# Side work of an attention step cut into pieces between score products, and 71 expert tiles for 72

## The chip, the cores and the metric

One core of one Trainium2 chip runs one program. The time is the device time in microseconds (us) of one execution; lower is better. TensorE (PE) does the matrix products, ScalarE (ACT) activations and copies, VectorE (DVE) element work and reductions, GpSimd (POOL) small chains and most large DMAs, SyncE (SP) the other DMAs.

## The reference, cut to what matters

Input: 16 sequences of 512 tokens of 256 float32 features, 16 heads of 16. There are two residual blocks.

```python
x = x + layernorm(attn(layernorm(x)))
x = x + layernorm(moe(layernorm(x)))
# attn(x): xn = layernorm(x) * gamma + beta; qkv = xn @ W_qkv.T + b_qkv
#   per head: softmax(q @ k.T / 4) @ v; then out = x + ctx @ W_out.T + b_out
# moe(x): softmax router over 8 experts, the best two chosen, weights a softmax of the two
#   probabilities; expert: (silu(x @ G) * (x @ U)) @ D, F = 512
```

## The kernel before

The program runs in order: preparation of the weights, attention with the routing of each token, `route` (expert weights split into two fp16 parts, the map from tiles to experts), `experts`, `finish`.

**Attention** has one pass of the loop (`iterations`, `body(b)`) per sequence, software-pipelined: in pass `b`, work of the sequences `b + 2` (load, first norm `stats1`, `y`, `z`), `b + 1` (`zt` transposes of z, `qk` and `v` projections, maxima), `b` (exponentials and context), `b - 1` (`cx`, `cn` transposes of the context, `out` projection, `lna`, second residual), `b - 2` (`xn2`, `xt`, router logits `lg`) and `b - 3` (routing, `ct`) lies side by side. A pass has 16 steps `s` of 4 slots `r`, written here (s, r). In each slot PE issues one product `sm` (scores, query by key, 512 columns), whose row maxima DVE takes (`a_mx`), and one product `stp` (scores transposed), whose exponential ACT takes (`a_probs`). `sm` and `stp` have two PSUM banks each, so PE can be two slots ahead of DVE and ACT: it waits on `max_done` and `exp_done` of two slots ago. In slot 1 of each step PE also issues four context products on 32 columns of the array each (`cacc`). So each engine's stream is one fixed order, and everything else of attention is placed into it by hand:

- `USES` lists PE's side work: (step, kind, number, lag). All of it stands in slot 3 (`TURN["pe"]`), after that slot's two score products, several kinds one behind the other. Each piece writes one of three PSUM banks (`misc`), handed out in turn by the order of the list; `bank_for` waits until the previous user of the bank has been copied out.
- `extras` on ACT and on DVE lists the copies out of those banks, and the norms. ACT's stand in slot 1, DVE's in slots 1, 2 and 3 by their place in the step's list; `ctx` (context out of its bank) in slot 3. A projection is split into a high and a low part: ACT writes the high part from the bank (`a_qk_hi`), DVE the low (`a_qk_lo`), and the bank is then free.
- `BY_TILE` work has four tiles; of these `stats1`, `stats3` and `lna` (`SPREAD`) put one tile in each slot, while `y`, `stats4` and `xn2` put all four in one slot, as ACT does with `z`.

`split3` is six products of full width: two halves of the contraction, each hi*hi, hi*lo, lo*hi. One `qk` projection is 6 products of 512 columns, `v` and `out` are 12 of 256 (two token halves). Four `qk`, two `v` and two `out` are made per sequence.

The q and k of two head groups go from `a_qk_hi`, `a_qk_lo` to DRAM (`qk_d`, 12 writes by SP) and back in another layout (`q_st`, `k_st`), then the maxima go the same way (`mt_d`, then `q_st`). SP's order in a pass is: maxima rows 1, `stack(b, 3)`, write q0/k0 of `b + 1`, `stack(b + 1, 0)`, maxima rows 2, `stack(b + 1, 1)`, maxima rows 3, write q1/k1, `stack(b + 1, 2)`, maxima rows 0. Group 0 of sequence `b + 1`, written after the DVE copies of steps 3 and 4, is first read by `sm` at (8, 0). In the same pass POOL stores `xn_d` after DVE's `xn_lo` (step 3), then loads `a_xp` and `a_yp` for the second residual, 512 KB each, and adds a bias to `a_yp` (L530), on which DVE's `out` copy waits.

**Experts**: tiles of 256 routed tokens. 16,384 token-expert pairs are 64 full tiles, and up to 7 more are needed since each expert's last tile may be partly filled. `tiles_of` rounds 71 up to a multiple of 8, to 72. Every tile is computed, filled or not.

## Time and profile before

| what | us |
|---|---|
| median of 3 runs | 2162.01 |
| lowest, highest | 2149.11, 2164.16 |
| profiled execution, its own time | 2148.18 |
| its span | 2146.6 |

The profile is of one execution; its time is 1.6 us more than its span and 13.8 us less than the median. In a window row the columns are: the stretch in us from the span's start, its length, then the busy time of PE, PEld (weight loads), DVE, ACT and POOL with the number of instructions in brackets, then the granted clock of TensorE (1.00 is 2.4 GHz, 0.50 is 1.2 GHz), the mean busy share of the DMA engines, and GB/s. In a timeline row they are: start, duration, engine, line, operation, tiles, shape, how many in a row, and in brackets the idle time before it and what ended it. "SPq" is a DMA issued by SyncE. Instructions that follow one another overlap in their durations, so their spacing is read from their starts.

### The profile page before, as it was taken

The numbers are of one execution on the slowest core, as the hardware profiler recorded it, in microseconds if no ns is written. First come the engines' busy times: TensorE is split into PE (matmuls) and PEld (weight loads), VectorE is DVE, ScalarE is ACT, GpSimd is POOL, SyncE is SP. The second block draws the span as 40 slices with busy tenths as digits, with TensorE's granted clock in tenths as the row PEclk, the third lists the DMA queues.
The fourth block names the chain that finished last, engine by engine and source line by source line (L and its number), as shares of the span: only waits on it lengthen the run. The fifth ranks groups of instructions, "written<-read, shape, count | busy, mean of one in ns | idle before, by whom it ended". The sixth has DMA issues, their size and how long they took to land. (4 is left out here: it accounts for less than half of the span.)

```text
span 2146.6 us, 40794 instructions
## 1 busy us (share of the span) xinstructions
PE 1728.2 (81%) x11479; PEld 1081.3 (50%) x11479; DVE 1358.1 (63%) x2849; ACT 1049.1 (49%) x1882; POOL 867.0 (40%) x1107
## 2 busy tenths in 40 slices
PE   2678888888988989998998888301999999999940
PEld 1333344444444444444444443301888888888840
DVE  5567877888888788888788875335333333333328
ACT  1145456556565656655666655123444444444425
POOL 3001111334323324433333333531566666666648
PEclk9588798999899899989889997555999999999975
DMA  5445545445455455454645531136598667666748
GB/s 163 124 115 174 185 118 129 135 116 159 105 138 150 106 135 150 123 140 115 156 107 129 149 96 51 50 100 171 88 169 166 122 102 100 104 98 105 104 81 273
DMA packets 249117, 273.78 MB, mean 128 GB/s; under 512 B 123168, under 2 KB 186784, under 8 KB 248864
## 3 DMA queue, kind: packets, MB, share of 16 engines
q1 hardware_dynamic: 178096, 154.92, 30.4%
q0 software_dynamic: 45424, 87.85, 19.8%
q10 hardware_dynamic: 25472, 29.36, 4.3%
q8 instruction: 76, 1.25, 0.3%
q14 instruction: 49, 0.40, 0.1%
HBM read 138.98 MB, written 114.16 MB: 118 GB/s over the span
## 5 line engine op out<-in xcount | busy, mean ns | idle before, releaser
L774 ACT ACTIVATE a_probs<-stp 128x512 f32<-128x512 f32 x1024 | 573.5, 598 | 513.9 <-PE stp L682 509.8
L954 DVE TENSOR_REDUCE a_mx<-sm 128x1 f32<-128x512 f32 x1024 | 680.4, 683 | 214.2 <-PE sm L674 212.0
L674 PE MATMUL sm<-k_st,q_st 48*128 48x512 f32 x1024 | 473.0, 515 | 119.5 <-DVE a_mx L954 81.9
L682 PE MATMUL stp<-q_st,k_st 50*128 50x512 f32 x1024 | 462.9, 514 | 25.3 <-DMA q_st<-mt_d 22.9
L674 PEld LDWEIGHTS sm<-k_st,q_st 48*128 48x128 f32 x1024 | 189.1, 204 | 490.5 <-DVE a_mx L954 306.9
L652 PE MATMUL cacc<-a_probs,v_aug 128*32 128x512 f32 x2048 | 310.3, 681 | 1.3 <-ACT a_probs L774 1.2
L1356 DVE SCALAR_TENSOR_TENSOR e_h<-ps_u,u_scale,e_sg 128x512 f32<-128x512 f32 x144 | 108.1, 751 | 305.4 <-PE ps_u L1274 305.4
L1244 POOL DMA_INDIRECT sum_d<-e_yw,e_pair x144 | 230.3, 1599 | 172.2 <-ACT e_yw L1330 144.2
L1272 PE MATMUL ps_g<-e_x_t,we_hi 128*128 128x256 f16 x576 | 157.6, 274 | 63.8 <-DMA e_x_t<-e_xg 63.5
L682 PEld LDWEIGHTS stp<-q_st,k_st 50*128 50x128 f32 x1024 | 184.7, 202 | 42.9 <-issue 18.2
L1319 ACT ACTIVATE e_sg<-ps_g,g_scale 128x512 f32<-128x512 f32 x144 | 99.0, 687 | 189.9 <-PE ps_g L1274 186.1
L465 POOL TENSOR_SCALAR a_rs<-a_st 128x4 f32<-128x4 f32 x48 | 11.0, 229 | 431.5 <-DVE a_st L791 431.5
L1233 POOL DMA_INDIRECT e_xg<-xn_d,e_pair x144 | 143.1, 994 | 97.5 <-DMA e_pair<-table_d 53.9
L1273 PE MATMUL ps_g<-e_x_t,we_hi 128*128 128x256 f16 x576 | 157.6, 274 | 0.0
L1274 PE MATMUL ps_g<-e_x_t,we_lo 128*128 128x256 f16 x576 | 157.6, 274 | 0.0
L1285 PE MATMUL ps_y<-we_hi,e_h_t 128*128 x576 | 157.0, 273 | 0.7 <-DVE e_h_t L1361 0.7
L1272 PE MATMUL ps_u<-e_x_t,we_hi 128*128 128x256 f16 x576 | 157.4, 273 | 0.0
L1273 PE MATMUL ps_u<-e_x_t,we_hi 128*128 128x256 f16 x576 | 157.4, 273 | 0.0
L1274 PE MATMUL ps_u<-e_x_t,we_lo 128*128 128x256 f16 x576 | 157.3, 273 | 0.0
L1287 PE MATMUL ps_y<-we_lo,e_h_t 128*128 x576 | 157.0, 273 | 0.0
L1286 PE MATMUL ps_y<-we_hi,e_h_t 128*128 x576 | 157.0, 273 | 0.0
L506 POOL DMA_INDIRECT table_d<-pay,a_row_i x128 | 126.6, 989 | 47.7 <-issue 34.1
(206 smaller groups left out, 2996.1 us busy)
## 6 DMA issues: line engine op xcount, KB each, us to landing
qk_d<-a_qk_hi SPq DMA_DIRECT2D x256, 128.0 KB, 2.4
q_st<-qk_d SPq DMA_DIRECT2D x128, 192.0 KB, 3.4
k_st<-qk_d SPq DMA_DIRECT2D x128, 192.0 KB, 4.3
qk_d<-a_qk_lo SPq DMA_DIRECT2D x128, 128.0 KB, 3.9
y_d<-a_y POOLq DMA_DIRECT2D x16, 512.0 KB, 4.7
a_xp<-in_L_attn_hidden_states POOLq DMA_DIRECT2D x16, 512.0 KB, 8.2
a_yp<-y_d POOLq DMA_DIRECT2D x16, 512.0 KB, 9.2
sum_d<-zeros SPq DMA_DIRECT2D x16, 512.0 KB, 4.1
```

The costliest lines, as they stand in the source:

```text
L652: last = te.matmul(cacc[32 * h:32 * h + 32, :], v_aug[:, jq, HG * gq + h, :], probs[:, jq % 2, h, :], start=(jq == 0), stop=(jq == 3), ski ...
L674: te.matmul(sm[r % 2][:], q_st[at:at + KR, ga, slot, t * P:(t + 1) * P], k_st[at:at + KR, ga, slot, :], start=True, stop=True).then_inc(sm ...
L682: te.matmul(stp[r % 2][:], k_st[at:at + KM, g, r // 2, j * P:(j + 1) * P], q_st[at:at + KM, g, r // 2, :], start=True, stop=True).then_inc ...
L774: sc.activation(probs[:, j % 2, r, :], stp[r % 2][:], ACT.Exp, scale=HD ** -0.5).then_inc(exp_done, 1)
L954: ve.reduce_max(mx[:, ga % 2, row:row + 1], sm[r % 2][:], AX_X).then_inc(max_done[r % 2], 1)
L1244: pool.indirect_dma_start(sum_d, bass.IndirectOffsetOnAxis(ap=pair[:, k, s, 2:3], axis=0), yw[:, k % 4, s, :], None, compute_op=ALU.add).t ...
L1272: te.matmul(out, weight("hi", e, at, P), x_hi, start=(c == 0), stop=False)
L1273: te.matmul(out, weight("hi", e, at, P), x_lo, start=False, stop=False)
L1274: last = te.matmul(out, weight("lo", e, at, P), x_hi, start=False, stop=(c == 1))
L1285: te.matmul(out, hh_, weight("hi", e, at, 256), start=(c == 0), stop=False)
L1286: te.matmul(out, hl_, weight("hi", e, at, 256), start=False, stop=False)
L1287: last = te.matmul(out, hh_, weight("lo", e, at, 256), start=False, stop=(c == 3))
```

## The change

**Attention.** `USES` gets a fifth field, the slots of the pieces. A `qk` or `out` projection is issued in two pieces, in slots 0 and 2 (for `qk` by half of the contraction, so that the first piece needs only the first half of z; for `out` by token half). `v` is issued in slots 2 and 3, and the second `v` moves from step 0 of the next pass to step 15. The router logits `lg` are issued in slots 0 and 3. Transposes stand singly in slots 0, 2 or 3; the maxima's (`mt`) stand one slot earlier. ACT's and DVE's copies move to match, one per slot: `qk` 1 is finished on DVE at (4, 0) in place of (4, 1), `xn_lo` at (3, 3) in place of (3, 2), `out` at (7, 0) and (8, 0) in place of (7, 1) and (8, 1). `y`, `stats4`, `xn2` on DVE and `z` on ACT put one tile into each slot. The number of products, copies and DMAs per pass is the same, and so is which of the three banks follows which in turn, save for the new order of the list.

**Experts.** `tiles_of` gives 71. The loops take a last group of 7; the table of pairs is 1/40 shorter.

```diff
-def split3(pe, out, stat_hi, stat_lo, mov_hi, mov_lo):
+def split3(pe, out, stat_hi, stat_lo, mov_hi, mov_lo, chunks=(0, 1)):
 
 
     n = len(stat_hi)
-    for c in range(n):
+    for c in chunks:
         pe.matmul(out, stat_hi[c], mov_hi[c], start=(c == 0), stop=False)
         pe.matmul(out, stat_hi[c], mov_lo[c], start=False, stop=False)
         last = pe.matmul(out, stat_lo[c], mov_hi[c], start=False, stop=(c == n - 1))
...
 USES = [
-    (0, "mt", 1, 0), (0, "v", 1, 0), (0, "zt", 0, 1),
-    (1, "cx", 3, -1), (1, "zt", 1, 1),
-    (2, "qk", 0, 1),
-    (3, "qk", 1, 1), (3, "cn", 0, -1),
-    (4, "mt", 2, 0), (4, "cn", 1, -1),
-    (5, "cx", 0, 0), (5, "xt", 0, -2),
-    (6, "out", 0, -1),
-    (7, "out", 1, -1),
-    (8, "mt", 3, 0), (8, "xt", 1, -2),
-    (9, "cx", 1, 0),
-    (10, "qk", 2, 1),
-    (11, "qk", 3, 1),
-    (12, "mt", 0, 1), (12, "lg", 0, -2),
-    (13, "cx", 2, 0), (13, "ct", 0, -3),
-    (14, "v", 0, 1),
+    (0, "mt", 1, 0, (2,)), (0, "zt", 0, 1, (3,)),
+    (1, "zt", 1, 1, (0,)), (1, "cx", 3, -1, (2,)),
+    (2, "qk", 0, 1, (0, 2)),
+    (3, "qk", 1, 1, (0, 2)), (3, "cn", 0, -1, (3,)),
+    (4, "cn", 1, -1, (0,)), (4, "mt", 2, 0, (2,)),
+    (5, "xt", 0, -2, (0,)), (5, "cx", 0, 0, (2,)),
+    (6, "out", 0, -1, (0, 2)),
+    (7, "out", 1, -1, (0, 2)),
+    (8, "xt", 1, -2, (0,)), (8, "mt", 3, 0, (2,)),
+    (9, "cx", 1, 0, (2,)),
+    (10, "qk", 2, 1, (0, 2)),
+    (11, "qk", 3, 1, (0, 2)),
+    (12, "lg", 0, -2, (0, 3)), (12, "mt", 0, 1, (2,)),
+    (13, "ct", 0, -3, (0,)), (13, "cx", 2, 0, (2,)),
+    (14, "v", 0, 1, (2, 3)),
+    (15, "v", 1, 1, (2, 3)),
 ]
...
-BY_TILE = ("stats1", "stats3", "stats4", "y", "lna", "xn2")
-SPREAD = ("stats1", "stats3", "lna")
...
-TURN = {"pe": (3, 3, 3), "act": (1, 1, 1), "dve": (1, 2, 3)}
-
-
-def turn_of(engine, kind, n):
-
-    return 3 if kind == "ctx" else TURN[engine][n]
-
-
-BANK = {(kind, i): n % NB for n, (_, kind, i, _) in enumerate(USES)}
+BANK = {(kind, i): n % NB for n, (_, kind, i, _, _) in enumerate(USES)}
...
-                def use(b, kind, i, d):
-
-                    bank = bank_for(b, kind, i)
+                def use(b, kind, i, d, piece, pieces):
+
+                    bank = bank_for(b, kind, i) if piece == 0 else misc[BANK[kind, i]]
                     if kind == "zt":
                         wait(pe, z_done, 4 * (d + 1))
                         last = turn(bank, z, i)
                     elif kind == "qk":
-                        wait(pe, free["zt"], 2 * (d + 1))
+                        wait(pe, free["zt"], 2 * d + piece + 1)
                         col = (i % 2) * 256 + (i // 2) * P
                         last = split3(te, bank[:], [W["wq_hi"][:, c, col:col + P] for c in range(2)],
                                       [W["wq_lo"][:, c, col:col + P] for c in range(2)],
-                                      [z_hi[:, c, :] for c in range(2)], [z_lo[:, c, :] for c in range(2)])
+                                      [z_hi[:, c, :] for c in range(2)], [z_lo[:, c, :] for c in range(2)], (piece,))
                     elif kind == "v":
-                        wait(pe, free["zt"], 2 * (d + 1))
-                        for half in range(2):
-                            tk = slice((2 * i + half) * P, (2 * i + half + 1) * P)
-                            last = split3(te, bank[:, half * 256:(half + 1) * 256],
-                                          [z_hi[:, c, tk] for c in range(2)], [z_lo[:, c, tk] for c in range(2)],
-                                          [W["wq_hi"][:, c, 512:768] for c in range(2)],
-                                          [W["wq_lo"][:, c, 512:768] for c in range(2)])
+                        if piece == 0:
+                            wait(pe, free["zt"], 2 * (d + 1))
+                        tk = slice((2 * i + piece) * P, (2 * i + piece + 1) * P)
+                        last = split3(te, bank[:, piece * 256:(piece + 1) * 256],
+                                      [z_hi[:, c, tk] for c in range(2)], [z_lo[:, c, tk] for c in range(2)],
+                                      [W["wq_hi"][:, c, 512:768] for c in range(2)],
+                                      [W["wq_lo"][:, c, 512:768] for c in range(2)])
...
                     elif kind == "out":
-                        wait(pe, free["cn"], 2 * (d + 1))
-                        for half in range(2):
-                            tk = slice((2 * i + half) * P, (2 * i + half + 1) * P)
...
                     elif kind == "lg":
-                        wait(pe, free["xt"], 2 * (d + 1))
-                        for t in range(4):
+                        if piece == 0:
+                            wait(pe, free["xt"], 2 * (d + 1))
+                        for t in range(2 * piece, 2 * piece + 2):
                             for c in range(2):
...
-                    last.then_inc(full[kind], 1)
+                    if piece == pieces - 1:
+                        last.then_inc(full[kind], 1)
...
                 def beside(b, s, r):
-                    uses = [u for u in USES if u[0] == s]
-                    for n, (_, kind, i, lag) in enumerate(uses):
-                        if r == turn_of("pe", kind, n) and there(b, lag):
-                            use(b, kind, i, b + lag)
+                    for at, kind, i, lag, slots in USES:
+                        if at == s and r in slots and there(b, lag):
+                            use(b, kind, i, b + lag, slots.index(r), len(slots))
 
...
                     elif kind == "z":
-                        wait(act, y_done, 4 * (d + 1))
-                        wait(act, rstd[1], 6 * (d + 1))
-                        wait(act, full["zt"], 2 * d)
-                        for t in range(4):
-                            sc.activation(z[:, t, :], y[:, t, :], ACT.Copy, scale=r2[:, t:t + 1]).then_inc(z_done, 1)
+                        if t == 0:
+                            wait(act, rstd[1], 6 * (d + 1))
+                            wait(act, full["zt"], 2 * d)
+                        wait(act, y_done, 4 * d + t + 1)
+                        sc.activation(z[:, t, :], y[:, t, :], ACT.Copy, scale=r2[:, t:t + 1]).then_inc(z_done, 1)
...
                 extras = {
-                    0: [("v", 0, 0), ("probs", 0, -3), ("ctx", 3, -1)], 1: [("v", 1, 0), ("zt", 0, 1)],
-                    2: [("zt", 1, 1), ("xn_hi", 0, -2)], 3: [("qk", 0, 1)], 4: [("qk", 1, 1), ("cn", 0, -1), ("ctx", 0, 0)],
-                    5: [("cn", 1, -1)],
-                    6: [("xt", 0, -2)], 8: [("ctx", 1, 0)], 9: [("xt", 1, -2)], 10: [("less", 0, -3)], 11: [("qk", 2, 1)],
-                    12: [("qk", 3, 1), ("ctx", 2, 0)], 13: [("lg", 0, -2)], 14: [("ct", 0, -3), ("z", 0, 2)],
+                    (0, 0): ("probs", 0, -3), (0, 2): ("v", 1, 0), (0, 3): ("ctx", 3, -1),
+                    (1, 0): ("zt", 0, 1), (1, 2): ("zt", 1, 1), (2, 2): ("xn_hi", 0, -2),
+                    (3, 0): ("qk", 0, 1), (3, 3): ("qk", 1, 1),
+                    (4, 0): ("cn", 0, -1), (4, 2): ("cn", 1, -1), (4, 3): ("ctx", 0, 0), (5, 3): ("xt", 0, -2),
+                    (8, 3): ("ctx", 1, 0), (9, 0): ("xt", 1, -2), (10, 1): ("less", 0, -3), (10, 3): ("qk", 2, 1),
+                    (11, 3): ("qk", 3, 1), (12, 3): ("ctx", 2, 0), (13, 0): ("lg", 0, -2), (14, 0): ("ct", 0, -3),
+                    (15, 1): ("v", 0, 1),
                 }
+                spread = {14: ("z", 0, 2)}
...
-                            for n, (kind, i, lag) in enumerate(extras.get(s, [])):
-                                if r == turn_of("act", kind, n):
-                                    extra(b, kind, i, lag)
+                            if (s, r) in extras:
+                                extra(b, *extras[s, r])
+                            if s in spread:
+                                extra(b, *spread[s], r)
...
                 extras = {
-                    0: [("xn2", 0, -2)], 1: [("mt", 1, 0), ("zt", 0, 1)], 2: [("cx", 3, -1), ("zt", 1, 1)],
-                    3: [("qk", 0, 1), ("xn_lo", 0, -2)], 4: [("qk", 1, 1), ("cn", 0, -1)],
-                    5: [("mt", 2, 0), ("cn", 1, -1)], 6: [("cx", 0, 0)],
-                    7: [("out", 0, -1), ("stats1", 0, 2)], 8: [("out", 1, -1)], 9: [("mt", 3, 0), ("stats3", 0, -1)],
-                    10: [("cx", 1, 0)], 11: [("qk", 2, 1), ("lna", 0, -1)], 12: [("qk", 3, 1), ("y", 0, 2)],
-                    13: [("mt", 0, 1), ("stats4", 0, -1)], 14: [("cx", 2, 0)],
+                    (1, 0): ("mt", 1, 0), (1, 1): ("zt", 0, 1), (1, 3): ("zt", 1, 1), (2, 0): ("cx", 3, -1),
+                    (3, 1): ("qk", 0, 1), (3, 3): ("xn_lo", 0, -2), (4, 0): ("qk", 1, 1), (4, 2): ("cn", 0, -1),
+                    (5, 0): ("cn", 1, -1), (5, 1): ("mt", 2, 0), (6, 0): ("cx", 0, 0),
+                    (7, 0): ("out", 0, -1), (8, 0): ("out", 1, -1), (9, 0): ("mt", 3, 0), (10, 0): ("cx", 1, 0),
+                    (11, 1): ("qk", 2, 1), (12, 0): ("qk", 3, 1), (13, 0): ("mt", 0, 1), (14, 0): ("cx", 2, 0),
                 }
+                spread = {0: ("xn2", 0, -2), 7: ("stats1", 0, 2), 9: ("stats3", 0, -1), 11: ("lna", 0, -1),
+                          12: ("y", 0, 2), 13: ("stats4", 0, -1)}
...
-                            for n, (kind, i, lag) in enumerate(extras.get(s, [])):
-                                if kind in SPREAD:
-                                    extra(b, kind, i, lag, r)
-                                elif r == turn_of("dve", kind, n):
-                                    for t in range(4 if kind in BY_TILE else 1):
-                                        extra(b, kind, i, lag, t)
+                            if (s, r) in extras:
+                                extra(b, *extras[s, r])
+                            if s in spread:
+                                extra(b, *spread[s], r)
...
-    n = KE * T // TE + E - 1
-    return -(-n // U) * U
+    return KE * T // TE + E - 1
...
-        def steps(eng, body, once=None):
-
-            for k in range(U):
-                body(k, k, 0)
-            if once:
-                once()
-            for o in range(1, NTL // U - 1):
-                for k in range(U):
-                    body(o * U + k, k, o)
-            for k in range(U):
-                body(NTL - U + k, k, NTL // U - 1)
+        def steps(eng, body):
+
+            for i in range(NTL):
+                body(i, i % U, i // U)
...
-                    for k in range(U):
+                    for k in range(min(U, NTL - i)):
...
-                body(0, 0)
-                for o in range(1, NTL // U - 1):
+                for o in range(-(-NTL // U)):
                     body(o, o * U)
-                body(NTL // U - 1, NTL - U)
-                down(NTL - 1, U - 1, first_weight(NTL - 1))
+                down(NTL - 1, (NTL - 1) % U, first_weight(NTL - 1))
...
```

## Rows read from the trace of the kernel before

**Rows 1.** The page, busy time and share of the span by engine.
```profile
PE 1728.2 (81%) x11479; PEld 1081.3 (50%) x11479; DVE 1358.1 (63%) x2849; ACT 1049.1 (49%) x1882; POOL 867.0 (40%) x1107
```

**Rows 2.** One line's instructions, L674 on PE: durations in ns, first and last start.
```profile
L674 PE MATMUL sm<-k_st,q_st x1024: 386/496/793, 65.9 to 1304.0; 48*128 48x512 f32 x171
```

**Rows 3.** Windows of pass 10 by steps: 0-1, 2, 3, 4-7, 8, 9-12, 13, 14, 15.
```profile
888.69:897.12 8.43, 8.40 (x57) 4.68 (x57) 7.40 (x18) 6.70 (x14) 5.71 (x12) 1.00 0.15 47
897.12:902.87 5.75, 4.35 (x24) 1.96 (x24) 4.58 (x12) 3.66 (x7) 4.41 (x5) 1.00 0.59 139
902.87:907.38 4.51, 4.51 (x27) 2.44 (x26) 3.64 (x6) 2.75 (x5) 0.00 (x0) 1.00 0.61 127
907.38:926.23 18.85, 17.45 (x102) 9.01 (x101) 16.38 (x38) 11.33 (x21) 4.66 (x4) 0.91 0.78 208
926.23:931.33 5.10, 3.48 (x22) 1.42 (x22) 3.79 (x13) 1.84 (x4) 2.93 (x6) 1.00 0.56 153
931.33:948.82 17.49, 16.72 (x99) 8.34 (x98) 16.15 (x40) 12.01 (x23) 3.62 (x3) 1.00 0.23 52
948.82:954.27 5.45, 4.90 (x27) 2.78 (x26) 4.80 (x15) 2.37 (x5) 0.00 (x0) 0.73 0.66 147
954.27:961.78 7.51, 7.36 (x30) 3.97 (x30) 4.25 (x13) 3.98 (x9) 5.34 (x16) 0.51 0.81 249
961.78:964.73 2.95, 2.45 (x18) 0.90 (x17) 2.03 (x5) 1.80 (x4) 1.48 (x8) 1.00 0.45 149
```

**Rows 4.** Waits in passes 3 to 13 (350 to 1197 us): total us, times, longest.
```profile
DVE a_mx L954 <- PE sm L674: 123.5, 144, 2.6
...
PE sm L674 <- DVE a_mx L954: 49.6, 91, 1.7
...
PE stp L682 <- DMA q_st<-mt_d: 14.4, 9, 1.7
...
PE misc L32 <- DVE a_z_lo L824: 12.7, 11, 1.2
```

**Rows 5.** Timeline of pass 10, steps 12 to 15: the lumps on DVE and ACT.
```profile
947.84 1.37 DVE L794 TENSOR_SCALAR a_y<-xa,a_st,a_rs 128x256 f32<-128x256 f32 x4
...
956.72 1.70 ACT L744 ACTIVATE a_z<-a_y,a_r 128x256 f32<-128x256 f32 x4
...
962.31 1.29 DVE L954 TENSOR_REDUCE a_mx<-sm 128x1 f32<-128x512 f32 x2 [2.23 <-PE sm L674]
```

**Rows 6.** Timeline of pass 10, from the q and k copies to step 8.
```profile
908.38 0.79 POOL L519 DMA_DIRECT2D xn_d<-a_xn_s  x1 [5.93 <-DVE a_xn_s L873]
...
910.19 0.75 DVE L831 SCALAR_TENSOR_TENSOR a_qk_lo<-misc,b_col,a_qk_hi 128x512 fp32r<-128x512 f32 x1 [0.59 <-ACT a_qk_hi L706]
...
919.00 2.37 POOL L530 TENSOR_TENSOR a_yp<-a_yp,bo 128x1024 f32<-128x1024 f32 x1 [8.34 <-DMA a_yp<-y_d]
...
920.43 0.78 SPq L422 DMA_DIRECT2D q_st<-qk_d  x2
...
926.39 0.53 SPq L431 DMA_DIRECT2D q_st<-mt_d  x2
...
928.35 0.61 PE L682 MATMUL stp<-q_st,k_st 50*128 50x512 f32 x2 [1.62 <-DMA q_st<-mt_d]
```

**Rows 7.** Window of 9 us inside that stretch.
```profile
909.00:918.00 9.00, 8.10 (x45) 3.77 (x41) 6.98 (x16) 5.88 (x11) 1.66 (x3) 0.81 0.97 274
```

**Rows 8.** Timeline of PE, pass 10: the end of a projection, and the end of step 15.
```profile
943.59 0.39 PE L33 MATMUL misc<-a_z_lo,wq_hi 128*128 128x512 f32 x1
...
943.82 0.40 PE L34 MATMUL misc<-a_z_hi,wq_lo 128*128 128x512 f32 x1
...
944.15 0.50 PE L674 MATMUL sm<-k_st,q_st 48*128 48x512 f32 x1
...
964.73 0.49 PE L674 MATMUL sm<-k_st,q_st 48*128 48x512 f32 x1 [0.50 <-DVE a_mx L954]
```

**Rows 9.** One line's instructions in `experts`, L1244 on POOL, two per tile.
```profile
L1244 POOL DMA_INDIRECT sum_d<-e_yw,e_pair x144: 1557/1587/1637, 1509.9 to 2071.9; - x144
```

21 lines of the change are left out of this document (12 added, 9 removed).

## The prediction, made before the changed kernel was run

> **What bounds the kernel now.** I read the shares of the page first, then the position of the score products, then windows cut at the steps of one pass, then waits, then timelines where a window shows an excess. No engine is busy throughout: PE is at 81%, DVE at 63% [rows 1]. Attention is the larger part: the 1,024 `sm` products, one per slot, start from 65.9 to 1304.0, so a slot is 1238.1 / 1023 = 1.210 us, a pass of 64 slots 77.5 us, and there are 16 passes [rows 2]. Pass 10 takes 76.04 us, the sum of its windows; DVE is busy for 63.0 us of it [rows 3]. DVE and PE take turns in waiting for each other: DVE waits 123.5 us in 11 passes for an `sm` product, 11.2 a pass, and PE 49.6 us for a maximum [rows 4]. The banks let PE run only two slots ahead, two maxima of about 0.6 us each (1.29 for two) [rows 5], while its side work arrives in lumps of 1.4 us and more in slot 3. When the lump is on PE, DVE runs dry; when it is on DVE (four tiles of `y`, 1.37 us) or ACT (four of `z`, 1.70 us) [rows 5], PE does. The reader is to see in the windows how far a step's length stands above DVE's busy time: 1.2 us in step 2, 1.3 in steps 9 to 12, 0.7 in 13, 4.2 in 14 and 15 together, 3.8 in 4 to 8 [rows 3]. DVE's busy time is the floor that no order of the side work can lower.
>
> One stretch has another bound. In pass 10 DVE ends the second k copy at 910.94; the writes to DRAM go out, `q_st` comes back from 920.43 on, the maxima's rows are issued at 926.39, and the first `stp` of step 8 starts at 928.35 after a wait for them, 17.4 us after that copy [rows 6]. Nine of 11 passes show this wait on PE, 14.4 us in all [rows 4]. It is a matter of DMA bandwidth as well as of latency: POOL's store of `xn_d` starts at 908.38 and two loads follow; from 909 to 918 the DMA engines are busy for 0.97 of the time [rows 6, 7].
>
> **The change part by part.**
>
> *Expert tiles.* Two scatters per tile, 143 intervals from 1509.9 to 2071.9: 3.93 us each, 7.86 per tile [rows 9]. The 72nd tile is empty whatever the routing, yet it is computed in full, and the tiles follow one another at this period to the end. Its removal gives 7.9 us, all on the path. The shorter last group and the smaller table cost nothing that I can find in a row; the table's clearing lies under the weights' preparation.
>
> *Steps 14 and 15.* They take 7.51 + 2.95 = 10.46 us, with DVE busy for 6.28 [rows 3]. TensorE's clock is granted at 0.51 in step 14 (the lower level, 1.2 GHz), so `v`'s 12 products take twice as long, `z` keeps ACT from its exponentials for 1.70 us, and DVE then waits 2.23 us [rows 5]. Step 15 has nothing on the side, and PE still waits 0.50 of its 2.95 us for DVE [rows 8]. After: `z` one tile per slot, `v` in two halves, and the second `v` fills step 15. An empty step needs 2.95 - 0.50 = 2.45 us of PE; a `v` is 12 products of half of 0.23 us [rows 8], 1.4 us. At 2.4 GHz both steps need 2 x (2.45 + 1.4) = 7.7 us; if step 14 stays at 1.2 GHz, 3.85 more, 11.5. The clock was at 0.73 in step 13, after PE had waited [rows 3]; with fewer waits I expect it to fall less often but not never, and take 8.7, a gain of 1.75. Ends: a gain of 2.8, a loss of 1.0.
>
> *Steps 0 and 1* lose that `v`: 8.43 us with PE busy for 8.40 and DVE for 7.40. 1.4 us go from PE, the floor is 7.40: I take 8.0, a gain of 0.4, the ends being 0 and 1.0.
>
> *Step 2.* PE waits for the low part of z, 12.7 us in 11 passes, 1.15 each [rows 4]. The first `qk` piece now needs only the first half, copied three slots earlier, the second piece the other half, also three slots earlier. PE cannot be further ahead than two slots, so this wait goes as a whole; next late is DVE with 4.58 of 5.75 us. Gain 1.05, ends 0.5 and 1.15.
>
> *Steps 9 to 13* (17.49 + 5.45 us, DVE 16.15 + 4.80): `qk` in halves, `y` and `stats4` by tile, each with the waits of one lump on DVE. Gain 0.5 + 0.4, ends 0 and 2.0. `stats4` now starts at (13, 0), two slots earlier than before, and waits for `x2`; the addition starts right behind `lna` and takes 2.4 us as the addition at 919.00 of the same size does [rows 6], and five slots of 1.2 us lie between. I cost it at nothing; if that cover were gone, it would be 1 us.
>
> *Steps 3 to 8.* 4.51 us in step 3 are PE's, unchanged. In 4 to 8 (23.95 us, DVE 20.17) cutting `out` and `cn` would shorten the compute, but the DMAs set the end. The second k copy ends a slot earlier, about 1.2 us; POOL's burst starts a slot later, since `xn_lo` does, and what both move is the same. If the 17.4 us stay, the gain is 1.2; if only the amount moved counts, 0 or slightly below: I take 0.6. The `out` copy on DVE moves a slot earlier too, toward the addition to `yp` that ends at 921.37 [rows 6]; a wait there stands in front of DVE's maxima, but delays a stretch that ends on the same DMAs.
>
> *The pieces' own cost.* PE starts products of a projection 0.23 us apart, but the next `sm` 0.33 after the last one: 0.10 us lost where full-width products give way to score products [rows 8]. Before there are 15 blocks of side work per pass, after 33. So 18 more blocks cost 18 x 0.10 = 1.8 us of PE; entering a block has no clear row, so the ends are 0 and double, 3.6. Much of it lies under DVE, which is the longer one in most steps; I take half, 0.9. The Trainium skill, in "TensorE: Matmul & The Clock Gate", Part 3, "The mechanism", speaks against this change: a weight load overlaps running products only when it goes to other rows of the array. A full-width product and a score product share rows, so by that rule every further block exposes a load on both sides; the trace shows 0.10 us on one side, and by the rule the whole 3.6 us would be PE's.
>
> *Other edges.* The third user back of a bank must be copied out: `mt` 2, `xt` 0, `cx` 0 now wait for DVE copies only two slots back. That copy stands on DVE in front of the maximum on which PE's next slot waits anyway. It costs something only if PE is the later one: 0.3 us each, 0.9 a pass as upper end, taken as nothing.
>
> *Sum.* Per pass 1.75 + 0.4 + 1.05 + 0.9 + 0.6 - 0.9 = 3.8 us, and 16 passes give 61 us. Against the profiled execution: 2148.2 - 7.9 - 61 = 2079. That execution is 13.8 us under the median of the three runs and 10.2 under their mean of 2158.4; I add 10 and predict **2089 us**.
>
> **Rivals**, each on the same footing (2158.4 as start, 7.9 off for the tile).
>
> - *More is recovered.* The gaps above DVE's busy time close but for steps 4 to 8, and the clock stays up: 13.0 - 3.2 = 9.8 us a pass less 2.8 for pieces is 7, 112 us in all: 2038. For it speaks that nearly all waits are of one kind [rows 4]; against it that an even order still alternates between a PE-heavy and a DVE-heavy slot.
> - *The DMAs take it back.* `qk` writes and POOL's three transfers now start within a slot of each other. Steps 4 to 8 grow by 1.0 us instead of shrinking by 0.6: 2.2 us a pass, 35 in all: 2115. For it: 0.97 busy [rows 7].
> - *Nothing moves in attention,* since what is gained at one lump is lost at the next slot: 2150. Against it: 1.15 us of step 2 has a single cause that goes.
> - *Slower.* The block changes make PE the later engine: 3.6 us a pass on the path with no gain to set against them, 58 us: 2208. It decides once the cost of the pieces passes the 4.7 us recovered, so the waits must not shrink and both sides of a block must cost; against it is that PE waits for DVE now.
>
> **How the numbers follow.** Chances: forecast 0.58, more 0.12, DMAs 0.14, nothing 0.08, slower 0.08. The range reaches from the first rival, 2040, to between the third and the DMA case with its bounds, 2142; beyond lie nothing moved and slower, and a tail below. A change under 1% (21.6 us) cannot be told from none here. Faster by over 1% (under 2140): 0.58 + 0.12 + 0.14 less a tail, 0.82; within 1%, 0.10; slower, 0.08.
>
> **What would show it.** Right: a pass of about 73.5 us by the first and last `sm`; no wait for z's low part in step 2; steps 14 and 15 near 8.7 us with fewer stretches at 1.2 GHz; DVE's wait for `sm` down from 11.2 to about 7.5 us a pass; experts 7.9 us shorter. Steps 4 to 8 near 23.4 us and still ended by a DMA. Wrong: more than 1 us a pass of new waits on bank copies, DVE waiting for `yp`, or `v` in steps 14 and 15 at 1.2 GHz in most passes.

## The result and the profile after

The kernel after took 2225.18 us (median of 4 runs, 2218.59 to 2246.0), the kernel before 2156.59 in the same comparison (4 runs, 2149.11 to 2164.16). The ratio is 1.033, with an interval of 1.028 to 1.038: slower by 69 us, where 2089 us had been forecast. The profiled execution took 2231.75 us, 1.4 more than its span of 2230.3. The experts kept their period, (2155.1 - 1600.6) / 141 = 3.93 us between scatters [rows 9], so the loss lies in attention: a pass is (1387.4 - 64.1) / 1023 x 64 = 82.8 us long, against 77.5 [rows 2]. The two profiled executions are 83.6 us apart where the medians are 69 us apart, so differences between the profiles are a little too large. The ratios below leave out one run each of a_early, a_whole and a_mid_y, which lay over 1.5% above the fastest of its kernel.

The page of the kernel after, busy time by engine, and two lines' instructions with first and last start:

```profile
PE 1848.4 (83%) x11407; PEld 1089.0 (49%) x11407; DVE 1367.6 (61%) x2846; ACT 1052.8 (47%) x1877; POOL 863.9 (39%) x1103
...
L666 PE MATMUL sm<-k_st,q_st x1024: 386/498/793, 64.1 to 1387.4; 48*128 48x512 f32 x171
...
L1231 POOL DMA_INDIRECT sum_d<-e_yw,e_pair x142: 1552/1587/1636, 1600.6 to 2155.1; - x142
```

PE's busy time rose by 120 us while it ran 72 products fewer [rows 1]. Most of that is work at the lower clock: the 10.6 us more of it in each of 16 passes (table below) would add some 85 us, an estimate. Windows of pass 10 of the kernel after, cut at the same steps as [rows 3] (0-1, 2, 3, 4-7, 8, 9-12, 13, 14, 15); the last two rows are stretches inside them:

```profile
943.44:950.94 7.50, 7.29 (x46) 3.07 (x46) 6.89 (x17) 5.90 (x13) 5.16 (x9) 1.00 0.02 3
950.94:955.43 4.49, 4.49 (x23) 2.06 (x24) 3.88 (x10) 2.75 (x5) 3.35 (x4) 1.00 0.75 160
955.43:960.41 4.98, 4.98 (x28) 2.10 (x24) 4.00 (x8) 3.53 (x7) 1.33 (x2) 1.00 0.60 117
960.41:980.09 19.68, 17.09 (x103) 8.34 (x102) 17.21 (x42) 11.60 (x22) 4.66 (x4) 1.00 0.72 203
980.09:988.17 8.08, 6.47 (x21) 2.38 (x22) 2.84 (x6) 1.79 (x3) 2.93 (x6) 0.56 0.45 99
988.17:1010.66 22.49, 21.09 (x101) 9.36 (x99) 18.11 (x39) 12.02 (x23) 3.62 (x3) 0.78 0.26 57
1010.66:1016.58 5.92, 5.92 (x27) 2.67 (x26) 4.02 (x11) 2.08 (x5) 0.00 (x0) 0.59 0.69 166
1016.58:1023.63 7.05, 6.69 (x31) 3.02 (x27) 4.82 (x14) 4.36 (x10) 4.03 (x10) 0.62 0.54 172
1023.63:1027.97 4.34, 4.34 (x30) 2.37 (x30) 2.81 (x5) 2.99 (x6) 2.79 (x14) 1.00 0.34 119
...
981.00:998.10 17.10, 15.74 (x55) 5.90 (x55) 9.74 (x25) 6.72 (x13) 3.44 (x7) 0.50 0.22 49
963.00:972.00 9.00, 8.71 (x50) 3.95 (x50) 8.22 (x21) 5.92 (x11) 1.80 (x3) 1.00 0.89 267
```

One pass is one sample, so the steps were also averaged over passes 3 to 13, from the start of the first `sm` of a step to that of the next step's. "Low clock" is the time in a pass in which the granted clock was at 1.2 GHz, added up from the trace. All in us:

| steps | before | after | forecast of the difference | measured |
|---|---|---|---|---|
| 0, 1 | 8.42 | 7.52 | -0.4 | -0.90 |
| 2 | 5.74 | 4.48 | -1.05 | -1.26 |
| 3 | 4.65 | 4.98 | 0 | +0.33 |
| 4 to 8 | 25.19 | 27.60 | -0.6 | +2.4 |
| 9 to 13 | 22.96 | 28.49 | -0.9 | +5.5 |
| 14, 15 | 10.05 | 10.03 | -1.75 | 0.0 |
| pieces, all steps | | | +0.9 | within the rows above |
| pass | 77.0 | 83.1 | -3.8 | +6.1 |
| low clock in it | 12.7 | 23.3 | fewer | +10.6 |

The whole loss begins near step 8. Steps 4 to 7 take 19.6 us in place of 19.4, and of the 2.4 us of the row 4 to 8 step 8 alone has 2.3 (8.05 in place of 5.77). Waits of the kernel after in passes 3 to 13 (362.8 to 1277 us), as in [rows 4], with the row for the keys of the kernel before ahead of them:

```profile
PE sm L674 <- DMA k_st<-qk_d: 3.7, 10, 0.6
```
```profile
DVE a_mx L951 <- PE sm L666: 184.2, 235, 2.9
...
PE sm L666 <- DVE a_mx L951: 29.6, 64, 1.2
PE sm L666 <- DMA k_st<-qk_d: 19.9, 11, 2.3
PE stp L674 <- DMA q_st<-mt_d: 17.4, 11, 1.7
DVE a_a L834 <- issue: 10.3, 9, 1.5
```

The wait for z is gone and PE waits less for maxima, as forecast [rows 4]. What grew is the wait for `k_st`, 19.9 us in place of 3.7: the first `sm` of step 8 now waits for keys 1.8 us in each of the 11 passes, and the first `stp` behind it still waits for the maxima. Together PE's wait there grew from 1.5 to 3.4 us a pass. The last row is DVE waiting for the bias addition to `yp`, which its bracket in a timeline calls "issue". DVE's own wait for `sm` did not fall from 11.2 us a pass to 7.5, as it should have by the prediction, but rose to 184.2 / 11 = 16.7. The chain through pass 10, timeline rows as in [rows 6]:

```profile
962.27 0.74 DVE L827 SCALAR_TENSOR_TENSOR a_qk_lo<-misc,b_col,a_qk_hi 128x512 fp32r<-128x512 f32 x1
...
962.52 0.79 POOL L510 DMA_DIRECT2D xn_d<-a_xn_s  x1 [5.75 <-DVE a_xn_s L869]
...
973.18 2.38 POOL L521 TENSOR_TENSOR a_yp<-a_yp,bo 128x1024 f32<-128x1024 f32 x1 [8.38 <-DMA a_yp<-y_d]
973.95 0.78 SPq L413 DMA_DIRECT2D q_st<-qk_d  x2
975.65 0.69 DVE L834 TENSOR_TENSOR a_a<-misc,a_yp 128x512 f32<-128x512 f32 x1 [1.03 <-issue]
...
980.09 0.50 PE L666 MATMUL sm<-k_st,q_st 48*128 48x512 f32 x1 [2.10 <-DMA k_st<-qk_d]
980.24 0.53 SPq L422 DMA_DIRECT2D q_st<-mt_d  x2
982.20 0.79 PE L674 MATMUL stp<-q_st,k_st 50*128 50x512 f32 x1 [1.61 <-DMA q_st<-mt_d]
```

Before, POOL's burst was on its way 2.6 us ahead of the end of the second k copy (908.38, and 910.19 + 0.75 [rows 6]); now it begins 0.5 us ahead of it (962.52, and 962.27 + 0.74 = 963.01). The busy share of the DMA engines in the 9 us that follow is 0.89, and was 0.97 before [rows 7], so it does not tell the two apart. The landings do: on the average of the passes the last of the q and k writes lands 11.0 us after the second k copy, against 9.4 before. From that copy to the first `stp` it is 982.20 - 963.01 = 19.2 us, against 17.4; averaged over the passes, 19.0 against 17.7. At 981.00, 0.4 us into the wait for the first `stp` and 3.0 us after the wait for the keys began, the clock falls, and it stays at 0.50 for 17.10 us while PE is busy for 15.74 of them.

A third thing stands in step 12. Timeline of pass 10:

```profile
1005.98 2.38 POOL L544 TENSOR_TENSOR a_x<-a_xp,a_a 128x1024 f32<-128x1024 f32 x1 [8.68 <-DVE a_a L790]
...
1006.93 1.58 DVE L790 TENSOR_SCALAR a_y<-xa,a_st,a_rs 128x256 f32<-128x256 f32 x1
...
1009.02 0.40 DVE L790 TENSOR_SCALAR a_y<-xa,a_st,a_rs 128x256 f32<-128x256 f32 x1
...
1009.16 0.50 PE L666 MATMUL sm<-k_st,q_st 48*128 48x512 f32 x1 [1.24 <-DVE a_mx L951]
```

The first tile of `y`, now in (12, 0), lies beside POOL's addition for the second residual and ends when that ends, after 1.58 us in place of 0.40; PE waits 1.24 us for the maximum behind it. This happens in all 11 passes; the tile takes 1.16 us too long on the average.

### The profile page after: what moved, and what is told of

It reads as the page before. It is cut to its first block and busy times, and to the rows that moved or that the text cites. A ratio compares the mean times of both kernels' runs of the same rounds, so it can differ in the third digit from the quotient of the medians.

```text
span 2230.3 us, 40584 instructions
## 1 busy us (share of the span) xinstructions
PE 1848.4 (83%) x11407; PEld 1089.0 (49%) x11407; DVE 1367.6 (61%) x2846; ACT 1052.8 (47%) x1877; POOL 863.9 (39%) x1103
## 5 line engine op out<-in xcount | busy, mean ns | idle before, releaser
L769 ACT ACTIVATE a_probs<-stp 128x512 f32<-128x512 f32 x1024 | 601.9, 600 | 593.4 <-PE stp L674 582.6
L951 DVE TENSOR_REDUCE a_mx<-sm 128x1 f32<-128x512 f32 x1024 | 688.5, 685 | 296.6 <-PE sm L666 291.8
L666 PE MATMUL sm<-k_st,q_st 48*128 48x512 f32 x1024 | 532.6, 549 | 96.2 <-DVE a_mx L951 48.4
L674 PE MATMUL stp<-q_st,k_st 50*128 50x512 f32 x1024 | 530.8, 549 | 34.3 <-DMA q_st<-mt_d 26.5
L666 PEld LDWEIGHTS sm<-k_st,q_st 48*128 48x128 f32 x1024 | 201.7, 208 | 524.4 <-issue 250.3
L645 PE MATMUL cacc<-a_probs,v_aug 128*32 128x512 f32 x2048 | 332.7, 728 | 1.3 <-ACT a_probs L769 1.2
L674 PEld LDWEIGHTS stp<-q_st,k_st 50*128 50x128 f32 x1024 | 200.3, 207 | 55.7 <-issue 26.8
```

The lines of the kernel that those rows point to most:

```text
L645: last = te.matmul(cacc[32 * h:32 * h + 32, :], v_aug[:, jq, HG * gq + h, :], probs[:, jq % 2, h, :], start=(jq == 0), stop=(jq == 3), ski ...
L666: te.matmul(sm[r % 2][:], q_st[at:at + KR, ga, slot, t * P:(t + 1) * P], k_st[at:at + KR, ga, slot, :], start=True, stop=True).then_inc(sm ...
L674: te.matmul(stp[r % 2][:], k_st[at:at + KM, g, r // 2, j * P:(j + 1) * P], q_st[at:at + KM, g, r // 2, :], start=True, stop=True).then_inc ...
L769: sc.activation(probs[:, j % 2, r, :], stp[r % 2][:], ACT.Exp, scale=HD ** -0.5).then_inc(exp_done, 1)
L951: ve.reduce_max(mx[:, ga % 2, row:row + 1], sm[r % 2][:], AX_X).then_inc(max_done[r % 2], 1)
```

## The experiments

The theory with which I went on had three parts: the chain of DMAs to step 8, the clock that falls in the wait at its end, and the meeting of DVE and POOL in step 12. What each run gave:

| kernel | ratio to before, interval | pass | chain | wait at step 8 | low clock |
|---|---|---|---|---|---|
| before | | 77.0 | 17.7 | 1.5 | 12.7 |
| after | 1.033, 1.028 to 1.038 | 83.1 | 19.0 | 3.4 | 23.3 |
| b_71 | 0.996, 0.993 to 0.999 | 78.0 | | 1.6 | |
| a_xnlo | 1.026, 1.021 to 1.031 | 83.1 | 19.7 | 3.7 | 23.0 |
| b_xnlo | 1.003, 1.000 to 1.006 | 77.6 | 18.2 | 2.0 | 14.9 |
| a_early | 0.990, 0.982 to 0.997 | 76.3 | 15.9 | 0.1 | 13.0 |
| b_early | 0.989, 0.985 to 0.993 | 74.6 | 15.0 | 0.1 | 9.9 |
| a_y | 1.018, 1.013 to 1.023 | 80.5 | 19.0 | 3.2 | 19.9 |
| a_early_y | 0.977, 0.970 to 0.983 | 75.2 | 17.9 | 0.2 | 11.8 |
| a_whole | 0.996, 0.993 to 0.999 | 77.1 | 17.6 | 0.0 | 13.7 |
| b_wait | 1.019, 1.014 to 1.024 | 79.8 | 18.9 | 3.4 | 16.1 |
| a_lump8 | 1.033, 1.029 to 1.038 | 84.1 | 18.9 | 3.4 | 24.8 |
| a_lump8_y | 1.026, 1.021 to 1.032 | 81.6 | 19.0 | 3.4 | 20.8 |
| a_mid_y | 0.971, 0.964 to 0.979 | 73.2 | 16.2 | 0.0 | 8.4 |
| a_mid_y_add | 0.964, 0.960 to 0.968 | 71.0 | 14.8 | 0.1 | 4.7 |

Names with a are made from the kernel after, with b from the kernel before. Pass, chain (second k copy to the first `stp` of step 8), wait and low clock are means over passes 3 to 13 of the profiled execution, in us. The ratios are from several runs of each kernel and are the measure; profiled executions of one kernel differ by some tenths of a per cent, as b_71's pass shows. Where the wait is 0.2 us or less, PE comes to step 8 later than the data, and the column "chain" measures PE's own time; there the chain is shorter than it says. Its first part can be compared in all: the q and k writes have landed 9.4 us after the second k copy in before, 11.0 in after, 9.8 in b_xnlo, 11.6 in a_xnlo, and 5.8 to 6.9 in the kernels with early loads.

### b_71: the tile alone

The kernel before with `tiles_of` and the loops of the kernel after; attention unchanged.

> The kernel before with 71 expert tiles and nothing else. Theory (the tile's period, 7.86 us): 7.9 us less than before, ratio 0.996. Rival (the tile loops' new form or the smaller table costs something): no gain or a loss, so that part of the 69 us would lie here.

The ratio of 0.996 is 8.4 us of 2156, with an interval of 2.8 to 14.2: the 7.9 us of the forecast. So attention alone lost about 77 us.

### a_early and b_early: POOL's loads ahead of its store

```diff
-                    if there(b, -2):
-                        i = b - 2
-                        wait(pool, xn_lo, i + 1)
-                        ...
-                        pool.dma_start(rows(xn2_d, i), ...)
                     if there(b, -1):
                         ... a_xp and a_yp loaded ...
+                    if there(b, -2):
+                        i = b - 2
+                        wait(pool, xn_lo, i + 1)
+                        ...
+                        pool.dma_start(rows(xn2_d, i), ...)
+                    if there(b, -1):
+                        ... the bias added to a_yp ...
```

> The kernel after, with POOL's two 512 KB loads (a_xp, a_yp) issued at the start of a pass, before the store of xn_d, so that they don't lie beside the writes of q and k. Theory D (the changed order runs into the DMA chain that ends at (8, 0); PE's wait of 3.4 us there lets the clock fall for 17 us in every pass): the wait at (8, 0) falls below 1 us, the stretch at 1.2 GHz in steps 8 to 10 goes, a pass falls from 83.1 to about 74 to 76 us, and the kernel ends 1 to 4% below before. Rival P (the pieces themselves thin PE's work out, so that the clock falls whether or not PE waits): the wait goes, about 2 us a pass, but steps 8 to 10 stay at 0.5, ratio about 1.015 to 1.02.

> The kernel before, with the same two loads at the start of a pass. Theory D: before has the same chain, a wait of 1.6 us at (8, 0) and 3 to 10 us at 1.2 GHz after it in most passes, so it gains too, 1 to 3 us a pass, ratio 0.98 to 0.99. Rival P: less than 1 us a pass.

In both, the loads no longer wait for `xn_lo`; they start in step 2 or at (3, 0), where POOL ends its routing writes. The kernel after goes from 1.033 to 0.990, the kernel before to 0.989. Windows of pass 10 of a_early, steps 4-7, 8, and 9-12:

```profile
902.23:920.07 17.84, 16.79 (x103) 8.41 (x103) 16.50 (x36) 10.99 (x21) 3.13 (x2) 1.00 0.64 189
920.07:924.24 4.17, 3.73 (x23) 1.48 (x21) 4.08 (x15) 2.28 (x4) 1.89 (x5) 1.00 0.75 173
924.24:942.85 18.61, 17.26 (x98) 8.26 (x98) 17.75 (x40) 12.02 (x23) 4.65 (x4) 1.00 0.33 72
```

Steps 8 to 12 take 22.8 us in place of 30.6, at full clock, and PE's wait at step 8 is 0.14 us. One edit that touches no product and no copy takes away the whole loss. What the DMAs did differs in nothing but order: the same bytes, in the engines before q and k are. The edit also removes DVE's wait for `yp` (0.9 us a pass), and no run parts the two; but that wait lay in a stretch that ended on the keys. The chain is also at fault in the kernel before, which had no such wait and gains 1.1% by the same edit. Not all that is won at step 8 is kept: in steps 13 to 15 of a_early the low clock takes 10.2 us a pass in place of 5.2, and they take 17.4 us in place of 15.4. After is not faster than before with the edit in both, so with the chain out of the way the rest of the change was still worth nothing.

### b_xnlo and a_xnlo: which of the two moves it was

```diff
-                    3: [("qk", 0, 1), ("xn_lo", 0, -2)], ...
+                    3: [("qk", 0, 1), ("none", 0, 0), ("xn_lo", 0, -2)], ...
```

for `xn_lo` at (3, 3) in the kernel before, and in the kernel after

```diff
-                    (3, 1): ("qk", 0, 1), (3, 3): ("xn_lo", 0, -2), ...
+                    (3, 1): ("qk", 0, 1), (3, 2): ("xn_lo", 0, -2), ...
```

> The kernel before with xn_lo on DVE one slot later, (3, 3) as in the kernel after. Theory (POOL's burst then lies more fully on the writes of the second q and k, and a longer wait at (8, 0) brings a longer stretch at 1.2 GHz): the time from DVE's second k copy to the first stp of step 8 grows from 17.4 to 18.5 or more, PE's wait there from 1.6 toward 3 us, low-clock stretches in steps 8 to 10 grow, ratio 1.01 to 1.02. Rival (the long stretch comes from the even, thin work of steps 8 to 10 in the kernel after): the wait grows by 1 us but the stretch stays at 3 to 10 us, ratio under 1.01.

> The kernel after with xn_lo alone moved back to (3, 2). Theory: the chain shortens from 19.0 to about 17.9 us, the wait at (8, 0) from 3.4 to about 2.4, and of the 6 us a pass 1 to 2 go away, ratio 1.015 to 1.025; the clock still falls, for the wait stays. Rival (only the volume of the transfers counts): no change, 1.033.

A slot of `xn_lo` costs the kernel before 0.3%. Giving it back to the kernel after yields 0.7% by the ratios, whose intervals overlap, and nothing in the profiled pass (83.1 us in both). Both theories missed. In b_xnlo the chain grew by 0.5 us, not by 1.1, and the ratio was the rival's. In a_xnlo it should have shrunk to 17.9 us and grew to 19.7, though POOL's store now starts 1.2 us ahead of the end of the k copy in place of 0.5; the copy itself ended 0.6 us earlier in the pass, and the first `stp` came at the same time. So the slot of `xn_lo` alone is not the cause: as long as the 1.5 MB lie beside q and k, the faster steps 4 to 6 run into the keys.

### a_y, a_early_y: the meeting in step 12

```diff
-                          12: ("y", 0, 2), 13: ("stats4", 0, -1)}
+                          13: ("stats4", 0, -1)}
...
+                            if (s, r) == (12, 2):
+                                for t in range(4):
+                                    extra(b, "y", 0, 2, t)
```

`y` as a lump again, but behind the addition. a_early_y has both edits.

> The kernel after, with the four tiles of y on DVE in one lump after the maximum of (12, 2), behind POOL's addition of x2, as before. Theory (the first y tile at (12, 0) meets POOL's addition and takes 1.58 us in place of 0.40, with PE waiting 1.24 us): 1.0 us a pass less, 16 us in all, ratio about 1.026 against 1.033 for after. Rival (the lump costs as much as the meeting): ratio as after.

> The kernel after with both edits, the loads at the start of a pass and y behind POOL's addition. If the two faults are separate, steps 12 to 14 give back 3 to 4 us of the 76.3 us a pass that the early loads alone left: a pass of about 72.5 us, ratio 0.96. Rival (the clock falls in steps 13 and 14 whatever stands there, for these steps were slow in every kernel so far): only the 1.2 us of the meeting, ratio 0.98.

The four tiles of `y` and the next steps 13 and 14 of pass 10 of a_y:

```profile
982.24 1.37 DVE L790 TENSOR_SCALAR a_y<-xa,a_st,a_rs 128x256 f32<-128x256 f32 x4
```
```profile
983.15:987.28 4.13, 4.08 (x26) 1.93 (x25) 4.10 (x12) 2.12 (x5) 0.00 (x0) 1.00 0.67 146
987.28:992.45 5.17, 4.82 (x29) 2.67 (x30) 4.89 (x15) 4.29 (x10) 2.62 (x4) 1.00 0.56 155
```

Undoing the cut of one operation gains 1.5% in the kernel after, and in a_early 1.3%, where the two intervals touch. Step 12 falls from 6.21 to 4.80 us; step 13 from 5.40 to 4.42, since the wait in step 12 had also let the clock fall (0.59 before the edit, 1.00 after it). Four tiles that stand alone take 1.37 us; cut, and beside POOL's addition, the first alone took 1.58. a_early_y missed its 72.5 us and 0.96 and came out at the rival's ratio, but not for the rival's reason. Steps 12 to 14 gave back 3.0 us, as the theory had it; steps 4 to 8 took 2.1 us more than in a_early (24.6 for 22.5), with 5.2 us a pass at the lower clock in steps 0 to 6 in place of 1.6. There POOL's other addition, to `yp`, met DVE's routing steps (0.9 us a pass in place of 0.5).

### a_whole: are the pieces worth anything?

a_early_y with each projection in one slot again; transposes and copies stay where the change put them.

```diff
-    (2, "qk", 0, 1, (0, 2)),
-    (3, "qk", 1, 1, (0, 2)), ...
-    (6, "out", 0, -1, (0, 2)),
...
-    (14, "v", 0, 1, (2, 3)),
+    (2, "qk", 0, 1, (2,)),
+    (3, "qk", 1, 1, (2,)), ...
+    (6, "out", 0, -1, (2,)),
...
+    (14, "v", 0, 1, (3,)),
```

> The same with projections not cut: qk and out whole in slot 2, v whole in slot 3, every copy where it is. Theory (cutting keeps PE's lumps under the two slots that it may run ahead): 1 to 2 us a pass slower than with pieces, about 1%. Rival (each further block costs 0.1 to 0.2 us of PE): 8 fewer blocks, 0.8 to 1.6 us a pass faster.

The pass grows from 75.24 to 77.09 us and the ratio from 0.977 to 0.996. The difference is in steps 9 to 13, 24.4 us in place of 22.1. So cutting the projections, the heart of the change, gains 1.9 us a pass once the chain and the meeting in step 12 are out of the way; the idea was sound and the loss lay beside it.

### b_wait: the wait alone, in the old arrangement

```diff
+                    if g == 2:
+                        sp.dma_start(mt_d..., mt[:, g % 2, :, :]...).then_inc(mt_twice, 16)
+                        wait(sp, mt_twice, 16 * (i + 1))
                     sp.dma_start(mt_d..., mt[:, g % 2, :, :]...).then_inc(mt_w, 16)
```

The maxima's rows of group 2 are written to DRAM twice, which lengthens the chain of the kernel before at its end.

> The kernel before, with the maxima's rows of group 2 written to DRAM twice, one after the other, so that PE's wait at (8, 0) grows by the trip of one such write, some 2 us, to about 3.4 us as in the kernel after; the compute streams are those of before. Theory L (a wait of 3.4 us at (8, 0) is enough for the long stretch at 1.2 GHz, whatever the order of the side work): steps 8 to 10 show 14 to 18 us at 1.2 GHz in most passes and a pass grows by 4 to 6 us, ratio 1.03 to 1.04. Rival O (the order after it decides how long the clock stays low): the wait grows but the stretch stays under 10 us, a pass grows by about 2 to 3 us, ratio 1.01 to 1.02.

A row of the waits of b_wait in passes 3 to 13, and the window behind step 8 of its pass 10:

```profile
PE stp L686 <- DMA q_st<-mt_d: 33.1, 11, 3.1
...
950.40:960.60 10.20, 9.91 (x38) 3.67 (x39) 5.83 (x13) 4.94 (x10) 1.27 (x2) 0.50 0.31 78
```

The wait is 3.4 us a pass, the same as in the kernel after, and the kernel is 1.9% slower: this much comes of the wait with the clock that it costs, 41 us. But the low clock after it lasts 3.4 to 10.2 us, 7.8 on the average of steps 7 to 11, where the kernel after has 18.0. So the wait explains that the clock falls, and not how long it stays down: rival O of the expectation held. The 3.4 us are not cut up alike, though: here 3.0 of them are one wait, in the kernel after they are two, of 1.8 and 1.6. The next run keeps them as they are.

### a_lump8 and a_lump8_y: is it the pieces that keep the clock down?

```diff
-    (8, "xt", 1, -2, (0,)), (8, "mt", 3, 0, (2,)),
-    (9, "cx", 1, 0, (2,)),
-    (10, "qk", 2, 1, (0, 2)),
+    (8, "xt", 1, -2, (3,)), (8, "mt", 3, 0, (3,)),
+    (9, "cx", 1, 0, (3,)),
+    (10, "qk", 2, 1, (3,)),
...
-                    ... (10, 3): ("qk", 2, 1),
+                    ... (11, 1): ("qk", 2, 1),
```

PE's side work of steps 8 to 10 in slot 3, as before the change, with the wait left in. a_lump8_y has `y` behind (12, 2) as well.

> The kernel after with PE's side work of steps 8 to 10 in slot 3 as before (second xt, third mt, second cx, third qk whole), and ACT's copy of that qk at (11, 1). Theory L: the wait of 3.4 us stays and so do 17 us at 1.2 GHz, ratio near 1.033. Rival O: the wait stays, the stretch falls to 10 us or less, 2 to 3 us a pass come back, ratio 1.01 to 1.02.

> The kernel after with PE's side work of steps 8 to 10 in slot 3 and y in one lump behind POOL's addition. In a_lump8 the low clock of steps 7 to 11 fell from 18.0 to 10.2 us a pass and that of the steps after grew from 5.3 to 14.6. Theory M (the first y tile meets POOL's addition, PE waits, and that wait starts the second stretch): the second stretch goes as it did in a_y, to under 4 us; the pass falls to 78 to 79 us, ratio 1.00. Rival (the clock's low time only moves, whatever starts it): 84 less the 1.2 us of the meeting, 82.5 to 83, ratio 1.02.

Right behind step 8 the low clock shortens, as rival O had it, from 18.0 to 10.2 us in every pass, with the waits unchanged. So the arrangement of the side work has a share in how long it lasts. But the ratio stays at theory L's 1.033: the time won there, 2.9 us in steps 8 to 10, is lost again in steps 13 to 15. Steps 13 to 15 of pass 10, first in a_lump8, then in the kernel after:

```profile
1008.17:1028.45 20.28, 19.92 (x82) 9.56 (x81) 11.71 (x30) 9.43 (x20) 8.54 (x25) 0.58 0.45 137
```
```profile
1010.66:1027.97 17.31, 16.95 (x82) 8.06 (x82) 11.64 (x30) 9.43 (x20) 6.83 (x23) 0.70 0.54 157
```

The same 82 products in 3 us more. a_lump8_y was to show whether the meeting in step 12 is what throws the clock down again. It is in part: it wins 2.5 us a pass, of which the meeting itself is 1.2; but steps 12 to 15 are still at low clock for 10.6 us a pass, so theory M fell for the most part. What decides how long TensorE stays at 1.2 GHz once it is there, with PE busy for 92 to 98% of the time, is open.

### a_mid_y and a_mid_y_add: the loads as early as they can be

a_mid_y is a_y with the two loads issued at the end of the pass before, ahead of the routing's last indirect writes:

```diff
+                def load(i):
+                    wait(pool, x2_done, i)
+                    ...
+                    pool.dma_start(xp[:], rows(x..., i)).then_inc(xp_in, 16)
+                    wait(pool, free["out"], 2 * i)
+                    wait(pool, y_out, 16 * (i + 1))
+                    ...
+                    pool.dma_start(yp[:], rows(y_d, i)).then_inc(yp_in, 16)
...
                     step(i, pay[:, :, :, 0:4:2], W["where"][:])
+                    if loads:
+                        load(i + 3)
...
-                        ... a_xp and a_yp loaded in step 3 ...
```

a_mid_y_add holds the bias addition until DVE's copy at (5, 1), away from the routing:

```diff
                         wait(pool, yp_in, 16 * (i + 1))
+                        if there(b, 0):
+                            wait(pool, free["mt"], 4 * b + 3)
                         nc.gpsimd.tensor_tensor(yp[:], yp[:], ...)
```

> The kernel after with y behind the addition, and the two loads issued at the end of the pass before, ahead of the routing's indirect writes (steps 0 to 1, where the DMA engines were busy 0.15 of the time), in place of step 3. If what kept a_early_y from 72.5 us a pass was that the loads still lay at (3, 0) to (4, 1) beside stack 3 and the k writes, a pass of 73 us and ratio 0.96. Rival (POOL's addition to yp meets DVE's routing steps in step 4 or 5 and starts a low clock there, wherever the loads are): as a_early_y, 75.2 us, 0.977.

> The kernel a_mid_y with POOL's addition to yp held until DVE has ended the maxima's copy at (5, 1), so that it falls between the routing steps at (5, 0) and (6, 0). In a_mid_y the routing step at (5, 0) met it in 11 of 11 passes, 0.81 us, with 0.86 us of PE waiting, and step 5 took 5.7 us in place of 4.3. Theory: 1.0 to 1.8 us a pass less, a pass of 71.5 to 72.2, ratio 0.958 to 0.964. Rival (the addition meets another DVE operation at (6, 0) or (6, 2) instead, or the out copy at (7, 0) waits for it): no gain, 0.971.

a_mid_y gives 0.971, with a pass of 73.2 us: its theory had the pass (73) and not the ratio (0.96). What is left in it is one more meeting, now of the other addition with the routing step, 11 times in 11 passes (pass 10 of a_mid_y):

```profile
869.37 2.38 POOL L525 TENSOR_TENSOR a_yp<-a_yp,bo 128x1024 f32<-128x1024 f32 x1
870.82 0.98 DVE L912 TENSOR_TENSOR a_hot<-a_pick,a_total 128x32 f32<-128x32 f32 x1
```

`a_hot` takes 0.18 us alone; PE waits 0.86 us for the maximum behind it. With the addition held, the kernel reaches 2080.26 us, 0.964 of before: the best of the study, with a pass of 71.0 us for 73.2 (the intervals of the two ratios overlap). Its pass 10 by steps 4-7, 8, 9-12, 13, 14, 15, and whole:

```profile
874.42:891.51 17.09, 16.80 (x103) 8.41 (x102) 15.74 (x36) 10.99 (x21) 3.17 (x2) 1.00 0.64 195
891.51:895.68 4.17, 3.83 (x23) 1.48 (x21) 4.08 (x15) 2.28 (x4) 1.90 (x5) 1.00 0.73 170
895.68:912.91 17.23, 17.11 (x98) 8.19 (x99) 16.24 (x39) 11.98 (x23) 4.67 (x4) 1.00 0.29 63
912.91:917.03 4.12, 4.07 (x26) 1.92 (x25) 4.09 (x12) 2.11 (x5) 0.00 (x0) 1.00 0.66 145
917.03:922.20 5.17, 4.82 (x32) 2.67 (x30) 4.89 (x15) 4.28 (x10) 1.49 (x3) 1.00 0.61 155
922.20:926.54 4.34, 4.34 (x31) 2.37 (x30) 2.77 (x5) 2.99 (x6) 3.54 (x13) 1.00 0.73 241
857.44:926.54 69.10, 67.72 (x395) 32.28 (x394) 62.58 (x148) 46.81 (x89) 26.09 (x42) 1.00 0.53 141
```

The clock is at 1.00 throughout, and PE is busy for 67.7 of 69.1 us: this pass is bound by PE. From after to here the mean pass loses 12.1 us: 2.6 from `y` (83.12 to 80.52), 7.3 from the loads issued earlier (80.52 to 73.24), and 2.2 from the held addition (73.24 to 71.03).

## Why the prediction was wrong

**What bounds the kernel now.** Right for the waits between DVE and PE, and right that steps 4 to 8 end on the DMAs. But I called DVE's busy time the floor, and with the waits taken away it was PE's (67.7 against 62.6 us in the rows above). The rows of the kernel before had said so: PE busy for 69.6 us of pass 10, partly at the lower clock, and DVE for 63.0 [rows 3].

**Steps 4 to 8: the step that failed first.** "The second k copy ends a slot earlier ... POOL's burst starts a slot later ... and what both move is the same. If the 17.4 us stay, the gain is 1.2; if only the amount moved counts, 0 or slightly below: I take 0.6." Measured: a loss of 2.4. I let the two moves stand against each other and took a mean of their prices, when the 17.4 us themselves grew with them: the q and k writes landed 1.6 us later after the copy, and the chain took 1.4 us more. That ate the whole of the 0.9 us by which the k copy came earlier in these steps: counted from the first `sm` of step 4, the first `stp` of step 8 starts after 21.6 us in place of 21.1. The compute in front of it shrank (steps 5 and 6 from 10.01 to 8.78 us), so that what was hidden became a wait. The other 1.9 us of the 2.4 lie behind the wait: from that `stp` to step 9 it is 6.0 us in place of 4.1, at the lower clock, and this had no term at all. The shorter head start of POOL's transfers (0.5 us in place of 2.6) goes with the longer chain in before, b_xnlo and after, but a_xnlo does not fit, so why the writes land later is not settled; that the transfers beside them are the load is shown by a_early. The rival "the DMAs take it back" had the chain, at 0.14, and a price of +1.0 for these steps, but not the clock. DVE's wait for `yp`, which I had named as a risk that "delays a stretch that ends on the same DMAs", came, 10.3 us in 9 times, and did lie in that stretch.

**Steps 9 to 13: a term that was not in the sum.** Forecast -0.9, measured +5.5; a_early, with the wait gone, has 24.7 us for them and b_early 22.5. I read in the row of step 13 that the clock was at 0.73 after PE had waited [rows 3], and used it for step 14; I did not ask what the wait at step 8 would do to the clock behind it, though I had forecast that this wait would stay. A wait of 3.4 us was followed by 17.1 us at 1.2 GHz; steps 8 to 10 took 20.4 us in place of 14.6, and with the wait removed 12.9. The Trainium skill, in "TensorE: Matmul & The Clock Gate", "HAM oscillation — how this bites in real kernels", describes this pattern, in which a wait for a DMA between bursts of products puts the array back to the slower rate and the next burst begins with it. The trace agrees in that the clock fell in such a wait, at 981.00; it then stayed low for 17.1 us, with PE busy for 15.74 of them.

**"I cost it at nothing."** I looked only at `stats4` against the second addition and found five slots between them. That is so; `stats4` waits for nothing. But the same addition now has the first tile of `y` beside it, since `y` went from one slot into four, and I had not laid the addition's 2.4 us over all that DVE runs in that time. It costs 1.16 us a pass, and the clock in step 13 besides. The Trainium skill has the rule in "SBUF — State Buffer", "Who interferes with whom": VectorE and GpSimd share a pair of memory ports which one instruction holds to its end, the other being blocked; which VectorE instructions use it depends on their operands and mode, and `tensor_reduce` never does. The trace agrees: `y` 1.58 us in place of 0.40, `a_hot` 0.98 in place of 0.18, the maxima, which are such reductions, 0.68 beside the addition as elsewhere. In the kernel before, the same kind of meeting lay in the routing step, an operation of 0.18 us that took up to 2.33; that cost 1.6 us a pass and is down to 0.3 in the kernel after, which is probably part of why steps 5 and 6 were faster. No term of the forecast had that gain; it was luck.

**Steps 14 and 15** were forecast at 8.7, "at 2.4 GHz ... 7.7". Measured 10.0 in the kernel after, and 9.5 in a_mid_y_add's pass 10 with the clock at 1.00 (5.17 + 4.34), so the clock is not the whole of it. As hoped, `v` is no longer at the lower clock in most passes: the low clock in these two steps fell from 5.1 to 1.5 us a pass, and still they took as long. Two terms were small. In step 15 PE is busy throughout; timeline of PE in that step of a_mid_y_add, its first piece of `v`:

```profile
924.30 0.38 PE L32 MATMUL misc<-wq_hi,a_z_hi 128*128 128x256 f32 x1
924.52 0.28 PE L33 MATMUL misc<-wq_lo,a_z_hi 128*128 128x256 f32 x1
924.64 0.28 PE L34 MATMUL misc<-wq_hi,a_z_lo 128*128 128x256 f32 x1
...
925.00 0.28 PE L34 MATMUL misc<-wq_hi,a_z_lo 128*128 128x256 f32 x1
925.20 0.49 PE L674 MATMUL sm<-k_st,q_st 48*128 48x512 f32 x1
```

A product follows its neighbour after 0.12 us, but the second follows the first after 0.22 and the next `sm` the last after 0.20: nearly 0.2 us for a block, on both of its sides. A `v` in two pieces is 0.90 x 2 = 1.8 us, not 1.4, and 2.45 + 1.8 is the 4.3 of the row. In step 14 I counted PE's need alone, 3.85 us, where DVE is busy for 4.89 of 5.17: the last maxima and tiles of step 13 fall into it, as PE runs two slots ahead.

**The pieces' own cost** was taken at 0.10 us a block and then halved, because much would lie under DVE. The upper end, 3.6 us a pass for 18 blocks, was the better number for PE: step 3 got two more blocks and 0.33 us, with PE busy for 4.98 of 4.98, which makes some 3.0 us for 18, an estimate. By the rule of the Trainium skill on weight loads ("TensorE: Matmul & The Clock Gate", Part 3, "The mechanism"), which I had cited and set aside, all of it would be PE's. The rows agree with that size where PE is the bound, but not with the reason: inside a projection every product has a weight load of 0.19 us on the same rows, and they follow one another after 0.12 us, so those loads are hidden. What a block costs at its two ends is shown, and not why. It did not decide the sign, since in a_whole the cut projections gain 1.9 us a pass net of it; the rival "slower" had the right side and the wrong mechanism.

**What held:** the tile (b_71); step 2, -1.26 for -1.05, where the wait for z disappeared; steps 0 and 1, -0.90 for -0.4, inside their ends; bank copies at nothing, no wait of PE on one being in the list. The forecast pass of 73.5 us exists, as a_mid_y's 73.2: it needed the transfers moved and `y` put back, which the change did not do, so the agreement is in the number alone.

**Open:** how long the low clock lasts (above); why the writes land later in the kernel after; and 7 us outside the passes, between the last `sm` and the first scatter of the experts, 205.9 us before and 213.2 after, for which no run was made.

## What to carry to other kernels

When compute in front of a chain of transfers gets faster, or a large transfer moves by a slot, price the collision: how late the small writes land beside the bulk, what then becomes visible as a wait, and at which clock the engine works after that wait. When an operation is spread over more slots, lay every slot that it now touches over the long additions of GpSimd. A sum that lists only waits removed will miss all three; a reordering of bulk loads that costs nothing is to be tried first: it took 4.2% off the kernel after and 1.1% off the kernel before.

## What the runs showed of the hardware

Waits of 3.4 us in all at the start of step 8 were followed by 18.0 us a pass at 1.2 GHz in the kernel after, and by 10.2 in a_lump8, where only the side work of steps 8 to 10 stands otherwise; in the old arrangement (b_wait) it was 7.8. In a_lump8 the clock came back 8 us sooner and was then low for longer in steps 12 to 15, while PE was busy for 19.92 of 20.28 us. At the lower clock a pass with more low time is not longer in proportion: steps 8 to 10 have 17.6 us of it in the kernel after and 1.2 in a_early, and cost 20.44 - 12.90 = 7.5 us more. Of these 1.4 are the wait for the first `stp` (the wait for the keys ends where step 8 begins), so 16.4 us at half the clock cost some 6. Writes of q and k, 128 KB each, had all landed 6.5 us after the second k copy with 1 MB of loads out of the way (a_early), and 11.0 us after it with them beside (the kernel after).
